# State-space stage: the order of TensorE's spreads, state sums, transposes and projections, and of ScalarE's squares

## The diff under test

On TensorE, `spread` now issues one half (B or C) for each call. The B half of unit u+2 and the C half of unit u+1 are issued after the state sum of unit u; before, both halves of unit u+1 were issued ahead of that sum. `normed` is cut in two: its transposes now stand ahead of the state sum of unit 0, and the convolution and the z projection (`convolved`) stand behind that sum and its spreads. `projected` stands behind the state sum and the C spread of unit 1. On ScalarE, the copy of the B and C rows (`parts`) stands ahead of softplus' exponential, and the four squares (`factors`) stand behind the decays of unit 3. No work is added or taken away.

```diff
@@ -571,12 +571,15 @@
                 for c in range(CH):
                     A(sp_a[:, c, :], TT[:, 0, T:2 * T], ACT.Abs, scale=col("w_dt", c), bias=col("b_dt", c))
                     link(A(sp_p[:, c, :], TT[:, 0, T:2 * T], ACT.Relu, scale=col("w_dt", c), bias=col("b_dt", c)))
-                link(A(sp_a, sp_a, ACT.Exp, scale=-1.0))
-                act.sem_inc(sp_ready, 1)
+                act.wait_ge(ssm_ps, 2 * b + 2)
+                A(parts[:, b % 2, :], TT[0:96, 1, 0:T], ACT.Copy).then_inc(bc_hi, 1)
+                A(sp_a, sp_a, ACT.Exp, scale=-1.0).then_inc(sp_ready, 1)
+
+            def factors(b):
+
+                act.wait_ge(sp_ready, b + 1)
                 for i, sq in enumerate(squares):
                     A(sq, sp_a, ACT.Square, scale=SQK, bias=centre[:, i:i + 1]).then_inc(squared, 1)
-                act.wait_ge(ssm_ps, 2 * b + 2)
-                A(parts[:, b % 2, :], TT[0:96, 1, 0:T], ACT.Copy).then_inc(bc_hi, 1)
 
             def decays(b, u):
 
@@ -610,6 +613,7 @@
             silus(0)
             act.wait_ge(consts_set, 1)
             softplus(0)
+            factors(0)
             act.wait_ge(ld_ident, 32)
             for c in range(CH):
                 A(diag_d[:, c, :], ident[:, :], ACT.Copy, scale=col("d_param", c))
@@ -645,6 +649,8 @@
                     silus(b + 1)
                     softplus(b + 1)
                 decays(b, 3)
+                if b + 1 < B:
+                    factors(b + 1)
                 if b == 0:
 
 
@@ -796,6 +802,8 @@
                 for r in range(R):
                     ins = nc.tensor.transpose(TT[:, 0, r * P:(r + 1) * P], xn[:, r, :], ident[:, :])
                 ins.then_inc(xnT_ps, 1)
+
+            def convolved(b):
                 pe.wait_ge(xnT_ready, b + 1)
                 if b >= 1:
                     pe.wait_ge(parts_ready, b)
@@ -820,19 +828,17 @@
                     ins = mm(TT[0:96, 1, 0:T], wt("wx_bc", c, 96), xc[:, b % 2, c, :], start=(c == 0), stop=(c == CH - 1))
                 ins.then_inc(ssm_ps, 1)
 
-            def spread(b, u):
+            def spread(b, u, which):
 
                 if u == 0:
                     pe.wait_ge(parts_ready, b + 1)
-
-                for which, used in ((0, b_used), (1, c_used)):
-                    if NU * b + u >= 1:
-                        pe.wait_ge(used, NU * b + u)
-                    for j in range(UN):
-                        i = which * NS + UN * u + j
-                        ins = mm(S[:, which * 1024 + j * T:which * 1024 + (j + 1) * T], sel[:, i:i + 1].to_broadcast([96, P]),
-                                 parts[:, b % 2, :], start=True, stop=True)
-                    ins.then_inc(bc_ps, 1)
+                if NU * b + u >= 1:
+                    pe.wait_ge((b_used, c_used)[which], NU * b + u)
+                for j in range(UN):
+                    i = which * NS + UN * u + j
+                    ins = mm(S[:, which * 1024 + j * T:which * 1024 + (j + 1) * T], sel[:, i:i + 1].to_broadcast([96, P]),
+                             parts[:, b % 2, :], start=True, stop=True)
+                ins.then_inc(bc_ps, 1)
 
             def state_sum(b, u):
                 if u == 0 and b >= 1:
@@ -918,17 +924,14 @@
             pe.wait_ge(ld_w, 16)
             pe.wait_ge(wconv_ready, 1)
             normed(0)
+            convolved(0)
             projected(0)
             pe.wait_ge(params_ready, 1)
-            spread(0, 0)
+            spread(0, 0, 0)
+            spread(0, 0, 1)
+            spread(0, 1, 0)
             for b in range(B):
                 for u in range(NU):
-                    if u == 2 and b + 1 < B:
-                        projected(b + 1)
-                    if u + 1 < NU:
-                        spread(b, u + 1)
-                    elif b + 1 < B:
-                        spread(b + 1, 0)
                     if b == B - 1:
 
                         if u == 0:
@@ -940,11 +943,20 @@
                             mm(TT[:, 0, 0:NH * DV], wt("wq", 0, D), wkb, start=True, stop=True).then_inc(wqk_ps, 1)
                         if u == 3:
                             queries(0)
+                    if u == 0 and b + 1 < B:
+                        normed(b + 1)
                     state_sum(b, u)
+                    gu = NU * b + u
+                    if gu + 1 < NU * B:
+                        spread((gu + 1) // NU, (gu + 1) % NU, 1)
+                    if u == 1 and b + 1 < B:
+                        projected(b + 1)
+                    if gu + 2 < NU * B:
+                        spread((gu + 2) // NU, (gu + 2) % NU, 0)
                     if b == B - 1 and u == 1:
                         s4_spectrum()
                     if u == 0 and b + 1 < B:
-                        normed(b + 1)
+                        convolved(b + 1)
                     if b == B - 2 and u == NU - 1:
                         s4_kernel(0)
                 if b == B - 1:
```

## The program it belongs to

```python
xn = (x - mu) / jnp.sqrt(var + LN_EPS) * ln_gamma + ln_beta
xb, z = jnp.split(xn @ W_in.T, 2, axis=-1)
xp = jnp.pad(xb, ((0, 0), (D_CONV - 1, 0), (0, 0)))
xc = jax.nn.silu(conv_b + sum((xp[:, k:k + T, :] * conv_w[:, k] for k in range(D_CONV))))
ssm_p = xc @ W_x.T
dt_raw, Bp, Cp = ssm_p[..., :1], ssm_p[..., 1:1 + D_STATE], ssm_p[..., 1 + D_STATE:]
dt = jax.nn.softplus(dt_raw @ w_dt.T + b_dt)
...
A_bar = jnp.exp(dt_t[:, :, None] * A[None])
h = A_bar * h + (dt_t * x_t)[:, :, None] * B_t[:, None, :]
y_t = jnp.einsum('bdn,bn->bd', h, C_t)
...
y = (y + D_param * xc) * jax.nn.silu(z)
return residual + y @ W_out.T
```

## The kernel as it stood

| | |
|---|---|
| time, median of 3 runs (lowest to highest) | 757.46 us (755.28 to 1237.95) |
| time of the profiled execution | 757.84 us |
| its span | 756.0 us |
| busy over the span: VectorE, TensorE matmul, ScalarE, GpSimd | 577.6, 516.5, 419.1, 151.8 us |
| 144 to 191 us: VectorE, TensorE matmul, ScalarE busy of 47.0 us | 39.42, 30.59, 24.55 us |
| VectorE multiply by B, one tile (L1167) | 1208 ns, 32 times |
| VectorE scan, one tile (L1174) | 2308 ns, 32 times |
| VectorE multiply by C, one tile (L1180) | 1204 ns, 32 times |
| TensorE sum of states, one matmul (L846) | 453 ns, 256 times |
| ScalarE decay, one state of one tile (L590) | 494 ns, 128 times |

### Its profile

One profiled execution on the slowest core, in us unless ns is written; L12 is line 12 of the kernel. 1 busy time (PEld: TensorE's weight loads), 2 busy tenths in 40 slices (PEclk: granted clock), 3 DMA queues, 4 the chain that ended last, 5 costly groups with the idle time before them and its releaser, 6 DMA issues.

```text
span 756.0 us, 8585 instructions
## 1 busy us (share of the span) xinstructions
PE 516.5 (68%) x2626; PEld 390.2 (52%) x2626; DVE 577.6 (76%) x1917; ACT 419.1 (55%) x692; POOL 151.8 (20%) x159
## 2 busy tenths in 40 slices
PE   2355757467577955674758879867978737695596
PEld 1234536355566522251635657635757636584386
DVE  2997897887879796979879888789898796655322
ACT  1849837246323454657366687476787564940162
POOL 1461025232010000403123013024023024100000
PEclk9658679878869975776795989998989968899689
DMA  8100000000024000000100000100000000000000
GB/s 251 55 0 1 0 0 2 0 1 0 1 94 169 1 0 1 0 2 0 34 0 0 2 1 0 41 1 1 1 0 1 9 0 2 0 1 8 0 1 7
DMA packets 6750, 13.07 MB, mean 17 GB/s; under 512 B 2237, under 2 KB 5418, under 8 KB 6314
## 3 DMA queue, kind: packets, MB, share of 16 engines
q1 hardware_dynamic: 6698, 12.48, 5.3%
HBM read 11.81 MB, written 0.52 MB: 16 GB/s over the span
## 4 chain that ended last, share of the span: by engine, by line
PE 37%; DVE 34%; ACT 16%; issue 9%; POOL 2%; DMA 1%; DVEq 0%; SPq 0%; POOLq 0%; ACTq 0%
PE M L1075 6%; PE TT L1064 6%; PE M L846 6%; DVE big L1433 5%; DVE cand L1357 5%; PE M L987 4%; DVE big L1174 3%; DVE big L1180 3%; DVE big L1167 3%; PE S L913 2%; ACT big L665 2%; DVE cand L1372 2%; PE TT L805 2%; ACT att L695 2%; DVE top L1376 1%
## 5 line engine op out<-in xcount | busy, mean ns | idle before, releaser
L913 PE MATMUL S<-ctxT,QT 97*128 97x512 f32 (+1 forms) x256 | 114.6, 598 | 45.1 <-ACT big L665 33.9
L1357 DVE MAX8 cand<-big 128x8 f32<-128x57 f32 (+1 forms) x896 | 126.7, 203 | 2.1 <-ACT big L665 2.1
L913 PEld LDWEIGHTS S<-ctxT,QT 97*128 97x128 f32 x256 | 54.0, 221 | 107.4 <-issue 62.7
L833 PE MATMUL S<-early,sel 96*128 96x256 bf16 x128 | 24.9, 339 | 76.3 <-DVEq L1182 52.7
L1064 PE MATMUL TT<-x2T,moe_w 128*128 128x256 f32 x256 | 68.9, 417 | 9.8 <-ACT shared L731 9.6
L846 PE MATMUL M<-big,ident 128*128 128x256 f32 x256 | 73.8, 453 | 1.6 <-DVE big L1180 1.6
L1174 DVE TENSOR_TENSOR_SCAN big<-big 128x1024 f32<-128x1024 f32 x32 | 72.5, 2308 | 3.0 <-ACT big L590 0.8
L1075 PE MATMUL M<-moe_w,shared 128*128 128x128 f32 x512 | 65.2, 286 | 10.8 <-DVEq L1534 10.1
L1433 DVE SCALAR_TENSOR_TENSOR big<-big,top,att 128x1601 f32<-128x1601 f32 x32 | 58.9, 1883 | 17.5 <-ACT att L695 15.8
L731 ACT ACTIVATE shared<-TT,cols 128x256 f32<-128x256 f32 x128 | 52.2, 472 | 36.1 <-PE TT L1064 35.6
L1075 PEld LDWEIGHTS M<-moe_w,shared 128*128 128x128 f32 x512 | 63.5, 200 | 14.3 <-issue 11.5
(11 more groups left out here) (263 smaller groups left out, 956.7 us busy)
## 6 DMA issues: line engine op xcount, KB each, us to landing
moe_w<-in_moe_w SPq DMA_DIRECT2D x2, 2048.0 KB
ctxT<-in_ctxT SPq DMA_DIRECT2D x4, 600.4 KB
wts<-in_wts SPq DMA_DIRECT2D x1, 1444.0 KB, 8.1
dft<-in_dft SPq DMA_DIRECT2D x1, 768.0 KB, 10.6
rows<-in_rows SPq DMA_DIRECT2D x1, 644.5 KB, 10.8
xs_<-in_x SPq DMA_DIRECT2D x1, 512.0 KB, 4.4
V<-in_conv SPq DMA_DIRECT2D x1, 512.0 KB, 9.1
idft<-in_idft SPq DMA_DIRECT2D x1, 512.0 KB, 12.0
```

The source lines that it names most:

```text
L913: mm(S[:, 512 * q:512 * q + w], QT[:, k, r * P:(r + 1) * P], ctxT[:, b % 2, 512 * q:512 * q + w], start=True, stop=True).then_inc(s_ps, 1)
L1357: link(nc.vector.max(cand[:, g % 2, q, :], s[:, t % 2, k, q * SEG:end]), q == NSEG - 1)
```

## A guess before measuring

VectorE was taken to bound the state-space stage. Waits of 18.2 us removed less 5.1 us added gave 13 us, less 1.5 us for TensorE's clock and collisions: 746 us forecast, range 740 to 754.

## Timing with the edit

Run time went down by 1.7%.

| | before | after |
|---|---|---|
| median of the runs | 757.67 us (755.28, 757.46, 757.89 and 1237.95) | 743.42 us (742.62 to 744.96, 4 runs) |
| profiled execution, its span | 757.84 us, 756.0 us | 744.96 us, 742.7 us |
| VectorE busy, 144 to 191 us of the span | 39.42 of 47.0 us | 44.91 of 47.0 us |
| TensorE matmul busy, the same stretch | 30.59 us | 33.26 us |
| state-space stage ends (last gating starts) | 247.78 us | 238.56 us |

The ratio of the times is 0.9832, with a 95% interval of 0.9801 to 0.9862. The run of 1237.95 us is left out of the ratio. The stretch of 144 to 191 us holds later work in the kernel after; for the same work, from the gating of the second sequence to that of the third, VectorE was busy for 43.80 us of 51.47 us before and for 43.88 us of 45.94 us after.

The account below looks back on a forecast made before the run.

Parts of the forecast that it names:

- 18.2 us of waits: Sequences 1 to 3: VectorE's waits before unit 2, the B/C split, the S4 gains and the gatings go, 18.2 us.
- 2 us to C that comes late: Second and third sequence: C now comes behind the state sum, costing VectorE 1 us in each of two sequences.
- the first 0.5 us: Second sequence, unit 0: the multiply by C, at 114.14 us before, starts about 0.5 us later behind sum and spread.
- The waits before the gatings: Last state sum no longer behind a C spread: 2.46, 1.39 and 1.16 us go in sequences 1, 2 and 3.
- lose 3.1 us: Last sequence, C for unit 1 behind the S4 kernel: some 3 us fall into a transfer wait, about 3.1 us lost.
- The 1.5 us taken off for "TensorE's clock and collisions": Allowance on the net gain of 13 us: 1.5 us for what TensorE's clock and collisions eat.
- the 13 of the sum: State-space stage: net gain of 13 us, 18.2 us of waits taken away less 5.1 us added by late C.
- the 11.5 of the forecast: State-space stage: the net gain of 13 us after 1.5 us is taken off for TensorE's clock and collisions.

## Afterwards

### Why the prediction was right

The forecast was 746 us with a range of 740 to 754, as the sum of VectorE's waits that a new order of TensorE and ScalarE takes away, less those that it makes. The kernel took 743.42 us. The main cause of the measured outcome is that VectorE, which bounds the state-space stage, no longer waits for work that stood behind something else in another engine's list: from the end of the second sequence to that of the third its work is the same, 43.8 us before and 43.9 us after, but it took 51.47 us before and 45.94 us after. Three moves share the gain.

- B's spread for unit 2 stands ahead of the next sequence's convolution. With it put back behind the convolution, all else changed, VectorE waited 1.98 and 2.31 us again and the kernel took 746.63 us, 3.3 us more by the ratios (0.9876 against 0.9832, with intervals that overlap).
- ScalarE copies the B and C rows ahead of the exponential and the squares. With ScalarE's old order and TensorE's new one VectorE waited 4.62 and 4.54 us before the split of B and C and the kernel took 750.59 us; with ScalarE's part alone it took 753.28 us, against 755.99 us of the kernel before in both comparisons. So neither engine's part gives the whole gain.
- The transposes of the next sequence stand ahead of the first state sum, so that ScalarE, which waited 6.22 us for them before, copies them 6.1 us earlier and is done in time with what VectorE needs for the S4 gains (the preparation of a later layer): a wait of 2.93 us goes. With TensorE's old order and ScalarE's new one that wait was 2.42 us, and it is absent from all six profiles with TensorE's new order. The transposes were not moved alone, and neither was the projection of B and C.

Point by point, in the profiled executions:

- Sequences 1 to 3 were to gain 18.2 us of waits and to lose 2 us to C that comes late, 16.2 us. They gained 13.1 us. The late C was sized too high: 0.1 us in the second sequence, nothing in the third (of the first 0.5 us that it was put at, the prediction's own figures give only 0.3). What the sum left out is that three short VectorE instructions ran into GpSimd's work: 1.24 us instead of 0.29 in the first sequence, 1.23 and 1.38 us instead of 0.28 and 0.41 in the second, 2.9 us in all. 0.62 us of a gating's wait stayed, where the last state sum took 6.29 us at a granted clock of 0.58. The rest, about 1.5 us, is small: of three waits 0.22 us each stayed, and the kernel after was 0.2 us late when the stage began.
- The waits before the gatings were put down to the C spread ahead of the last state sum. That is only part of it. The sum now starts 1.25 us behind the start of the last multiply by C instead of 3.27 us (first and third sequence), but what VectorE then waits for is also the sum's clock: with ScalarE's part alone, and TensorE's old order, that sum took 3.62 us at a clock of 1.00 in these two sequences, and neither gating waited.
- The last sequence was to lose 3.1 us, since C for unit 1 comes behind TensorE's work for the S4 kernel (that of the later layer) and a state sum, with the rest hidden in a wait for a transfer. It lost 3.9 us. This term was nearly right: the wait for C was 5.81 us, the waits for the transfer, for B and for the decays behind it went, and 2.2 us were lost by the time VectorE copied the spectrum of the later layer. With that spread alone moved ahead of the kernel of the later layer, the stretch from the third gating to the last took 2.75 us less.
- In the same sequence another 1.7 us went where the prediction had named nothing: with its spreads and the sum before done earlier against VectorE, TensorE stood still for 4.20 us before the last state sum, and the clock was at 0.68 over the sum instead of 1.00, 5.38 us for 16 matmuls. Filled with matmuls, that wait ended in a sum of 3.72 us and the kernel took 740.75 us, ratio 0.9804 against 0.9832. The 1.5 us taken off for "TensorE's clock and collisions" stands for this and for the 2.9 us above, and was too small by 3 us.
- The stage so gained 9.2 us, not the 13 of the sum or the 11.5 of the forecast. Behind it, where nothing was changed, 4.1 us came on top. The prediction did not have this step at all; it is why the total, 13.3 us, came out a little above the forecast and not below. The mechanism was right, but that the number came so near is in part luck: two errors of 2 to 4 us had opposite signs.

The 4.1 us go with TensorE's clock again. The attention multiplies the mean weights by V in chains of 26 matmuls, for which ScalarE and VectorE wait. The second of them in the kernel before, by TensorE's timeline:

```profile
365.98 5.29 PE L987 MATMUL M<-att,V 128*128 128x128 f32 x26 [0.63 <-ACT att L705]
```

and in the kernel after:

```profile
356.08 3.17 PE L999 MATMUL M<-att,V 128*128 128x128 f32 x26 [0.69 <-ACT att L711]
```

The granted clock over the two was 0.58 and 1.00. This one gives 2.1 us and the first such chain 0.25 (5.91 and 5.66 us). Five short matmuls ahead of the second give 0.5 us (1.33 us at a clock of 0.50, 0.81 us at 1.00). Two more steps of 0.6 us lie in stretches of 24 and 30 us whose mean clock rose from 0.98 to 1.00 and from 0.89 to 0.94; which matmuls gave them is not shown. From 470 us on both kernels keep their distance of 13.2 us. In the two profiles with TensorE's old order both chains were slow (5.91 and 5.29 us, 5.92 and 5.29 us); in each of the six with the new one only one was (5.3 to 5.9 us), and the other took 3.17 us. Whether the change brings this, or only moved the work to where the clock happened to stand better, is open: from the last gating to the end the six kernels with TensorE's new order, the changed one and five variants, took 502.4 to 504.1 us, and the two with the old one 508.1 and 508.2 us, but with one profile of each, and the runs of one kernel spread by 1.9 to 2.9 us (old order: 2.6 to 6.2 us). Putting C behind the state sums is no cause of the gain: with C back ahead of the sums the kernel took 742.20 us, ratio 0.9824 against 0.9832.

### What to carry to other kernels

Where one engine bounds a stage, list its waits with their releasers and ask of each what stood ahead of the releasing instruction in its own engine's list; such a wait can be taken away by reordering alone, but its gain lasts only as far as the next producer is early enough too, so move both in one change (with one of the two moved, a wait of 2.5 us grew to 4.6). A move that is free where its user comes a multiply and two scans later, some 7 us, can cost 3 us where a long piece of other work stands in the list (a wait of 5.81 us here), so look at the first and the last round apart. And before trusting the sum, look at what an engine will stand beside once it comes earlier: GpSimd's work beside short VectorE instructions, and a TensorE wait ahead of a chain that others wait for.

### What the runs showed of the hardware

**Short VectorE instructions beside GpSimd.** Second sequence of the kernel after, VectorE and GpSimd:

```profile
120.00 5.13 POOL L424 TENSOR_TENSOR moe_w<-moe_w,att 128x512 f32<-128x512 f32 x4 [4.54 <-DVE big L1186]
...
122.32 0.42 DVE L1157 TENSOR_TENSOR early<-TT,early 64x256 f32<-64x256 f32 x1 [0.22 <-ACT early L575]
122.77 1.23 DVE L1158 CAST early<-early 64x256 bf16<-64x256 f32 x1
...
124.03 1.38 DVE L1159 TENSOR_TENSOR early<-early 32x256 bf16<-32x256 f32 x1
```

The subtraction that reads PSUM and one SBUF operand (L1157) takes its usual 0.42 us in the middle of GpSimd's four instructions. The cast and the subtraction with two SBUF operands take four and three times their 0.28 and 0.41 us, each about as long as one GpSimd instruction (1.27 us). With ScalarE's old order, where the cast started 2 us after GpSimd had ended, they took 0.28 and 0.41 us. The Trainium skill, page "SBUF — State Buffer", section "SBUF: two separate sides", has VectorE and GpSimd arbitrate for one port pair that is an exclusive lock and not a share of bandwidth, held for a whole instruction, by VectorE in its two-port modes or with two SBUF inputs. The rows above agree, if the cast ran in a two-port mode; no row names the mode, but the cast takes 0.28 us where the subtraction takes 0.41 us for the same 256 elements.

**TensorE's clock after a wait.** The last state sum behind 4.20 us without a matmul ran at a mean clock of 0.68, 5.38 us, and behind 24 matmuls in that wait at 1.00, 3.72 us. A wait of 1.59 us at the same place in the kernel before did no harm (clock 1.00):

```profile
244.05 3.69 PE L846 MATMUL M<-big,ident 128*128 128x256 f32 x16 [1.59 <-DVE big L1180]
```

But the length of the wait alone does not decide. In the changed kernel two state sums behind waits of 3.09 and 2.38 us kept the clock of 1.00; with ScalarE's order put back, the sum behind the same 2.38 us ran at 0.68:

```profile
85.48 3.72 PE L852 MATMUL M<-big,ident 128*128 128x256 f32 x16 [3.09 <-DVE big L1192]
...
222.13 3.72 PE L852 MATMUL M<-big,ident 128*128 128x256 f32 x16 [2.38 <-DVE big L1192]
```

and with ScalarE's old order:

```profile
229.76 5.41 PE L846 MATMUL M<-big,ident 128*128 128x256 f32 x16 [2.38 <-DVE big L1186]
```

What else decides is not shown here. The Trainium skill, page "TensorE: Matmul & The Clock Gate", section "What's actually happening", says that the array has two clocks, 1.2 and 2.4 GHz, and is throttled unless recent activity releases it. The sums behind the empty and behind the filled wait agree, a mean of 0.68 being a mixture of the two. The clock was still at 1.00 in the wait of 4.20 us itself, and the loss came in the sum behind it.
